# Query-key products of a chunked delta rule, packed by column, with the mask packed by ScalarE

### What does this kernel compute?

```python
q = _l2norm(qkv[:, :, 0]); k = _l2norm(qkv[:, :, 1]); v = qkv[:, :, 2]
alpha = sigmoid(x @ Wg.T + bg); beta = sigmoid(x @ Wb.T + bb)
def step(S, inp):
    q_t, k_t, v_t, a_t, b_t = inp
    Sk = einsum('bhij,bhj->bhi', S, k_t)
    S = a * (S - b * Sk[..., :, None] * k_t[..., None, :]) + b * v_t[..., :, None] * k_t[..., None, :]
    o = einsum('bhij,bhj->bhi', S, q_t)
    return (S, o)
_, outs = lax.scan(step, S0, (qT, kT, vT, aT, bT))
```

### What does the change do?

The products of queries and keys are formed for the pairs with query at or behind key only, 288 columns instead of 512, one GpSimd instruction per key column instead of one per component, in the layout that the factors read. TensorE sums them in two groups (key columns 0 to 2, then 3 to 7). The mask `dmq` is computed without waiting for the VectorE product `gq`, and ScalarE copies it, column by column, into the packed `masks`. `gq` stands before the second solve step instead of behind it. `FACTORS_AFTER` moves one output factor from behind the last transfer term to behind the fifth.

```diff
--- before.py
+++ after.py
@@ -44,7 +44,8 @@
     WARM_H = 1
     WARM_SCORES = 1
     KK_NEAR = 2
-    FACTORS_AFTER = (0, 0, 0, 0, 0, 1, 1, 6)
+    FACTORS_AFTER = (0, 0, 0, 0, 1, 1, 1, 5)
+    QK_NEAR = 3
     assert sum(FACTORS_AFTER) == C
     NO = 4
 
@@ -186,6 +187,8 @@
         s_vch = sem("vector_chain")
         s_pch = sem("pool_chain")
         s_mask = sem("masks")
+        s_dmq = sem("query_masks")
+        s_packed = sem("query_masks_packed")
         s_place = sem("attention_constants")
 
 
@@ -227,7 +230,10 @@
             gm = gb("gm", [P, N, C])
             bgs = gb("bgs", [P, N, C])
             dmq = gb("dmq", [P, N, C, C])
-            am = gb("am", [P, N, C, C])
+            qk_at = [N * sum(C - i for i in range(j)) for j in range(C + 1)]
+            QK = qk_at[C]
+            am = gb("am", [P, QK])
+            masks = gb("masks", [P, QK])
             tmp = gb("tmp", [P, D])
             wz = gb("wz", [P, N, C, R])
             kd = gb("kd", [P, N, C, DH])
@@ -264,6 +270,11 @@
             kkp = tb1[:, TB - DH * PAIRS:TB].rearrange("p (d c) -> p d c", d=DH)
             k_psum = bank(0).rearrange("p (d n i) -> p d n i", d=DH, i=C)
             q_sums = bank(7)[:, 0:L]
+
+            def qk_column(flat, j):
+                return flat[:, qk_at[j]:qk_at[j + 1]].rearrange("p (n i) -> p n i", n=N)
+
+            qkp = amp[:, :, :, :, :].rearrange("p d n i j -> p (d n i j)")[:, 0:DH * QK].rearrange("p (d c) -> p d c", d=DH)
 
             def column(flat, j):
                 return flat[:, pairs_at[j]:pairs_at[j + 1]].rearrange("p (n i) -> p n i", n=N)
@@ -651,22 +662,24 @@
                                bgs[:, :, :].unsqueeze(3).broadcast_to([P, N, C, DH]), ALU.mult).then_inc(s_rhs, 1)
 
             pool.wait_ge(s_qraw, 1)
-            for d in range(DH):
-                pool.tensor_tensor(amp[:, d], q4[:, d].unsqueeze(3).broadcast_to([P, N, C, C]),
-                                   k4[:, d].unsqueeze(2).broadcast_to([P, N, C, C]), ALU.mult).then_inc(s_amp, 1)
-
+            for j in range(C):
+                pool.tensor_tensor(qkp[:, :, qk_at[j]:qk_at[j + 1]].rearrange("p d (n i) -> p d n i", n=N), q4[:, :, :, j:C],
+                                   k4[:, :, :, j:j + 1].broadcast_to([P, DH, N, C - j]), ALU.mult).then_inc(s_amp, 1)
+
+            pool.wait_ge(s_root, 2)
+            pool.tensor_tensor(dmq[:, :, :, :], dm[:, :, :, :], over_rows(roots[:, 1, :]).broadcast_to([P, N, C, C]), ALU.mult).then_inc(s_dmq, 1)
             pool.wait_ge(s_qscaled, 1)
-            link(pool.tensor_tensor(dmq[:, :, :, :], dm[:, :, :, :], over_rows(roots[:, 1, :]).broadcast_to([P, N, C, C]), ALU.mult))
             pool.tensor_tensor(qg[:, :, :, :], q_raw[:, :, :].rearrange(n3, i=C),
                                gq[:, :, :].unsqueeze(3).broadcast_to([P, N, C, DH]), ALU.mult).then_inc(s_qg, 1)
             pool.wait_ge(s_amc, 1)
-            link(pool.tensor_tensor(am[:, :, :, :], am[:, :, :, :], dmq[:, :, :, :], ALU.mult))
+            pool.wait_ge(s_packed, C)
+            link(pool.tensor_tensor(am[:, :], am[:, :], masks[:, :], ALU.mult))
 
 
             for j in range(C):
                 pool.wait_ge(s_wz, j + 1)
                 pool.tensor_tensor(pp[j][:, :, :, :], wz[:, :, j:j + 1, :].broadcast_to([P, N, C - j, R]),
-                                   am[:, :, j:C, j:j + 1].broadcast_to([P, N, C - j, R]), ALU.mult).then_inc(s_pp, 1)
+                                   qk_column(am, j).unsqueeze(3).broadcast_to([P, N, C - j, R]), ALU.mult).then_inc(s_pp, 1)
 
             link(pool.memset(place[:, :, :, :, :], 0.0))
             heads = ident[:, 0:PLACED * 2 * DH].rearrange("p (j g d) -> p j g d", g=2, d=DH)
@@ -799,8 +812,11 @@
             act.activation(roots[:, 1, :], inverse[:, 1, :], ACT.Sqrt).then_inc(s_root, 1)
 
 
+            act.wait_ge(s_dmq, 1)
+            for j in range(C):
+                act.activation(qk_column(masks, j), dmq[:, :, j:C, j], ACT.Copy).then_inc(s_packed, 1)
             act.wait_ge(s_ams, 1)
-            act.activation(am[:, :, :, :].rearrange("p n i j -> p (n i j)"), bank(3), ACT.Copy).then_inc(s_amc, 1)
+            act.activation(am[:, :], bank(3)[:, 0:QK], ACT.Copy).then_inc(s_amc, 1)
 
 
             for f in range(2):
@@ -1078,6 +1094,10 @@
                     half = slice(f * HALF, (f + 1) * HALF)
                     dve.tensor_tensor(tb[:, f, j], wz[:, half, j, :].unsqueeze(2).broadcast_to([P, HALF, DH, R]),
                                       kd_psum[:, half, j, :].unsqueeze(3).broadcast_to([P, HALF, DH, R]), ALU.mult).then_inc(s_tb, 1)
+                if j == 1:
+                    dve.wait_ge(s_root, 2)
+                    link(dve.tensor_tensor(gq[:, :, :], gm[:, :, :], by_chunk(roots[:, 1, :]), ALU.mult))
+                    dve.sem_inc(s_qscaled, 1)
                 if j < C - 1:
                     m = C - 1 - j
                     t4 = solve_tmp[:, 0:N * m * R].rearrange("p (n i r) -> p n i r", n=N, r=R)
@@ -1092,10 +1112,6 @@
                     dve.sem_inc(s_lm, 1)
                     link(dve.reciprocal(inverse[:, 1, :], ss[:, 1, :]))
                     dve.sem_inc(s_inverse, 1)
-                if j == 1:
-                    dve.wait_ge(s_root, 2)
-                    link(dve.tensor_tensor(gq[:, :, :], gm[:, :, :], by_chunk(roots[:, 1, :]), ALU.mult))
-                    dve.sem_inc(s_qscaled, 1)
 
 
             dve.wait_ge(s_tbo, 1)
@@ -1418,9 +1434,10 @@
 
 
             pe.wait_ge(s_vz, 1)
-            for d in range(DH):
-                pe.wait_ge(s_amp, d + 1)
-                last = pe.matmul(bank(3), ident[:, :], amp[:, d].rearrange("p n i j -> p (n i j)"), start=(d == 0), stop=(d == DH - 1), skip_group_check=True)
+            for done, columns in ((QK_NEAR, slice(0, qk_at[QK_NEAR])), (C, slice(qk_at[QK_NEAR], QK))):
+                pe.wait_ge(s_amp, done)
+                for d in range(DH):
+                    last = pe.matmul(bank(3)[:, columns], ident[:, :], qkp[:, d, columns], start=(d == 0), stop=(d == DH - 1), skip_group_check=True)
             last.then_inc(s_ams, 1)
 
             def transfer_term(i):
```

### What did one profiled run look like?

The page is one execution under the profiler, slowest core; times in us unless marked ns, Lnnn a source line. Parts: engine busy times, 40 slices in busy tenths (PEclk is TensorE's granted clock), DMA queues, the critical chain, the costliest instruction groups (busy, mean ns, idle before and its releaser), DMA issues.

```text
span 219.0 us, 3714 instructions; the slowest of 8 cores (213.6 to 219.0 us)
## 1 busy us (share of the span) xinstructions
PE 196.1 (90%) x1296; PEld 131.1 (60%) x1297; DVE 155.9 (71%) x360; ACT 96.8 (44%) x187; POOL 110.3 (50%) x196
## 2 busy tenths in 40 slices
PE   7898999989999959886879999998875999999993
PEld 7737974335798847833223434433332899999992
DVE  5558788995999384075887898877884367862960
ACT  4476201001211052165457988789685553433320
POOL 2512793999699990000055766756563377350000
PEclk9997589999999996599997999999999799999999
DMA  5400000000000000112752611112010600003301
GB/s 97 123 0 3 1 0 0 1 0 3 0 0 0 3 0 0 53 46 77 197 89 60 222 35 49 48 48 52 1 52 2 179 16 0 0 4 98 94 9 40
DMA packets 10994, 9.32 MB, mean 43 GB/s; under 512 B 1328, under 2 KB 9408, under 8 KB 10976
## 3 DMA queue, kind: packets, MB, share of 16 engines
q1 hardware_dynamic: 10688, 8.69, 15.1%
q10 hardware_dynamic: 288, 0.39, 0.6%
HBM read 7.82 MB, written 1.26 MB: 41 GB/s over the span
## 4 chain that ended last, share of the span: by engine, by line
PE 48%; DVE 34%; DMA 6%; issue 6%; ACT 4%; POOL 1%; DVEq 0%; ACTq 0%; SPq 0%; POOLq 0%
PE psum L1616 6%; PE psum L1576 5%; PE psum L1681 4%; DVE sh L1109 4%; DVE sprod L1107 3%; DVE tb L1079 3%; DVE negm L1192 3%; DMA wmod_sb<-wmod 3%; PE psum L1601 3%; PE psum L1645 2%; PE psum L1391 2%; PE psum L1646 2%; PE psum L1647 2%; PE psum L1432 2%; DVE wz L1086 2%
## 5 line engine op out<-in xcount | busy, mean ns | idle before, releaser
L1192 DVE TENSOR_REDUCE negm<-psum 128x1 f32<-128x512 f32 x64 | 41.1, 685 | 7.8 <-PE psum L1576 5.9
L886 ACT ACTIVATE ex<-psum 128x1024 f32<-128x1024 f32 x32 | 32.8, 1024 | 9.9 <-PE psum L1601 9.6
L1645 PE MATMUL psum<-h_hi,w_hi 128*128 128x256 f32 x72 | 26.3, 365 | 0.0
L924 ACT ACTIVATE ex<-psum 128x256 f32<-128x256 f32 x36 | 13.7, 382 | 22.7 <-PE psum L1647 22.7
L1295 DVE TENSOR_TENSOR hid<-psum,ex 128x256 f32<-128x256 f32 x36 | 14.7, 421 | 12.6 <-ACT ex L924 12.2
L1576 PE MATMUL psum<-ks,qs 64*128 64x512 bf16 x64 | 22.7, 398 | 0.8 <-DVE ks L1183 0.4
L1616 PE MATMUL psum<-ex,v_ext 128*32 128x256 f32 x256 | 21.3, 406 | 0.0
L1646 PE MATMUL psum<-h_hi,w_lo 128*128 128x256 f32 x72 | 20.8, 289 | 0.0
L1681 PE MATMUL psum<-hid,w_down 128*128 128x256 f32 x72 | 20.5, 382 | 0.3 <-DVE hid L1302 0.3
L1647 PE MATMUL psum<-h_lo,w_hi 128*128 128x256 f32 x72 | 20.7, 288 | 0.0
L685 POOL TENSOR_TENSOR amp<-py,sh 128x1024 f32<-128x1024 f32 x7 | 17.6, 2546 | 2.2 <-ACT py L815 2.2
(11 more groups left out here) (265 smaller groups left out, 398.8 us busy)
## 6 DMA issues: line engine op xcount, KB each, us to landing
w_raw<-w_experts SPq DMA_DIRECT2D x9, 256.0 KB, 2.6
w_down<-w_experts SPq DMA_DIRECT2D x1, 1152.0 KB, 7.7
cb_first<-combine_rows SPq DMA_DIRECT2D x8, 128.0 KB, 3.0
ex<-combine_rows SPq DMA_DIRECT2D x8, 128.0 KB, 3.1
score_rows<-parts SPq DMA_DIRECT2D x2, 240.0 KB, 2.6
qs<-score_rows SPq DMA_DIRECT2D x2, 240.0 KB, 4.6
ks<-score_rows SPq DMA_DIRECT2D x2, 240.0 KB, 5.8
wmod_sb<-wmod ACTq DMA_DIRECT2D x1, 384.0 KB, 6.0
```

What stands on the lines that cost most here:

```text
L886: act.activation(ex[:, n % NX], psum[:, 3 + 2 * (n % 2):5 + 2 * (n % 2), :], ACT.Exp, scale=SCALE).then_inc(s_ex, 1)
L1192: dve.tensor_reduce(negm[:, w % 2, i // 2, i % 2:i % 2 + 1], ring_bank(u), AX, ALU.max, negate=True).then_inc(s_rel_dve, 1)
L1645: pe.matmul(dst, w_hi[:, e, columns], rhs_hi, start=start, stop=False, skip_group_check=True)
```

### How fast was the old version?

| | |
|---|---|
| median of 3 runs | 222.32 us (220.88 to 224.0) |
| profiled execution | 220.76 us |
| its span on the slowest core (core 2) | 219.0 us |
| spans of the 8 cores | 213.6 to 219.0 us |
| mean granted TensorE clock of the 8 cores | 0.938 (core 2) to 0.976 |
| busy: PE / DVE / ACT / POOL | 196.1 / 155.9 / 96.8 / 110.3 us |
| chain that ended last | PE 48%, DVE 34%, DMA 6%, issue 6%, ACT 4%, POOL 1% |

### What was predicted before the run?

VectorE's solve and transfer products were taken to set the pace until 51.3 us, TensorE following. Gains of 0.51 us idle plus most of a further wait, 0.73 us together, gave 222.3 - 0.7 = 221.6 us, range 219.8 to 223.2.

### What happened to the run time?

Run time went down by 0.6%.

The changed kernel takes 220.44 us (median of 20 runs, 219.17 to 221.71) against 221.63 us for the kernel before (20 runs, 220.21 to 224.0). The ratio is 0.994, with a 95% interval of 0.9911 to 0.9969: faster by 0.3 to 0.9%, that is 0.7 to 2.0 us. The chip has a second, slower state in some executions: ratios, intervals and comparisons at equal clock leave these out, medians do not, so a ratio need not be that of the medians.

What follows compares the result with a forecast made beforehand.

Steps and rivals of the forecast that it cites:

- TensorE catches up anyway, so faster sums only make it wait longer: Query-key stage: TensorE, caught up by 44 us, waits for VectorE's transfer products; little of the 3 us saved lies on the path.
- The moved factor is worth 0.73 us: Around the row at 46.61 us: one earlier output factor fills 0.51 us idle and hides most of a further wait inside.
- The last transfer term itself gains only about 0.1 us: End of TensorE's transfer terms: the last ends almost where it did, perhaps 0.1 us earlier, since the factor's time comes back.
- The gain reaches the end through GpSimd's sixth output product: Product ending at 72.26 us releases TensorE's sums and the segment ends, so some 0.7 us reach the kernel's end.
- GpSimd's packed products take 4.6 us, TensorE's sums 4.0 us: Query-key products: 288 of 512 columns remain, so sums fall from 7.04 to about 4.0 us, products from 8.25 to 4.6.
- The risk: TensorE's clock falls in the new pauses: Pauses over 1 us between 37 and 46 us slow later TensorE work, adding some 5 us: 227 us; slower by over 2%: 0.03.

### Why was the prediction right?

The forecast was 221.6 us, 0.7 us below the 222.3 us of before, with no clear gain or loss; measured were 220.44 against 221.63 us, a ratio of 0.994 (0.9911 to 0.9969). The 222.3 us were the median of three runs; over 20 runs the kernel before takes 0.7 us less, so more than half of the 1.2 us between forecast and result comes from the starting point.

The main cause is the order of TensorE's instructions, not the packing. A transfer term is TensorE's sum of VectorE's transfer products of one column; the stage is counted from VectorE's first transfer product to its product with `row_mask`, which takes up the segment ends. Moving one output factor from behind the last transfer term to behind the fifth, alone and in the unpacked kernel, gave the whole gain of the stage: the segment ends started after 46.80 us, as in the changed kernel (46.81), against 47.57 us in the kernel before. Packing with the old order gave nothing there: 47.58 us. The moved factor fills a pause of 0.51 us in which TensorE waited for VectorE's sixth pair of transfer products, and hides a further 0.26 us inside that term, which takes 1.72 instead of 1.98 us. That the order also carries the device time is less firm: the times of the slowest core do not tell the two parts apart, and an estimate from the spans of all cores at equal granted clock gives 0.8 us to the order alone and 0.3 us to the packing alone, each give or take about 0.4 us.

Step by step:

- *TensorE catches up anyway, so faster sums only make it wait longer.* Right. The sums of query-key products fell from 7.04 to 4.56 us, and TensorE then paused 0.32, 1.04 and 0.78 us before later transfer terms, each time for VectorE, whose pace had not changed (its fourth and fifth pairs of transfer products start 2.76 us apart in both kernels).
- *The moved factor is worth 0.73 us (0.51 of pause and 0.22 inside the row).* Right: GpSimd's run of output products starts 28.03 us behind the first transfer product, 28.79 before, 0.76 us less.
- *The last transfer term itself gains only about 0.1 us.* Right: ScalarE's first copy behind it starts 0.12 us earlier (24.32 against 24.44 us).
- *The gain reaches the end through GpSimd's sixth output product.* Right as far as the stage goes: the chain of waits still holds that product, TensorE's sums of it and the segment ends, and these start 0.76 us earlier. They moved with GpSimd's run, which works through its seven products without a pause, and not with VectorE's states, which begin only 0.12 us earlier. On the device the centre of the interval, 1.3 us, is larger than 0.76 us, which lies inside it. The remaining 0.5 us are not explained by anything in the traces, and need not be real. Three cores at the same mean clock of 0.968, none with a clock drop between 76 and 93 us, took 139.5 us (before), 137.6 and 139.3 us (both changed) from the segment ends to their end, so cores differ by more than what is left.
- *GpSimd's packed products take 4.6 us, TensorE's sums 4.0 us.* Mis-sized: 6.07 and 4.56 us. The estimate scaled by elements or columns, but eight ever shorter instructions don't shrink that way: of GpSimd's the one of 512 elements took 1.16 us, that of 64 took 0.41 us. It cost nothing, as TensorE waited only 0.34 us for them, off the path.
- *The risk: TensorE's clock falls in the new pauses, those over 1 us.* It did not come in the changed kernel: behind a pause of 1.04 us the granted clock stayed at 1.00, and so it did on all 8 cores from 36 to 48 us. The danger was real all the same. In the unpacked kernel with output factors from the third transfer term on, TensorE waited 2.06 us for GpSimd on one core, the clock then read 0.58 from 44 to 46 us, and the next transfer term took 3.50 us instead of 1.88; from 48 us on, TensorE working without a pause, it read 1.00 again. The Trainium skill, page "TensorE: Matmul & The Clock Gate", Part 1, section "What's actually happening", says that the throttled state is the default and that activity releases it. The granted clock falling behind the pause and returning under work agrees.

What the packing did buy is room. With it GpSimd has its first factor product early enough for TensorE to take output factors from behind the third transfer term on. With that order the segment ends came after 45.70 us, 1.1 us below the changed kernel, while the same order without packing gave 48.65 us, later than before (48.21 us on the best core, whose clock did not fall). The device time of the packed one was 219.36 us in the median of 6 runs, with an interval for its ratio to the kernel before (0.9838 to 1.0024) that does not prove a gain.

### What carries over to other kernels?

When work is taken from an engine that already waits for another, look where its next waits are: the time comes back only if the order of its instructions puts other ready work into them. A change that packs work and also moves an instruction should be split before it is judged; here the one moved output factor carried all of the stage's gain, and the packing only allowed a better order that was not used. Where device times of the slowest core scatter by 1 to 2%, times between two rows of the same core tell such parts apart to a few hundredths of a microsecond.

### What did the runs show of the hardware?

Most of the spread of the cores goes with TensorE's clock, at equal work: over the 48 cores of six runs of the kernel before, a straight line of the span on the mean granted clock accounts for 87% of the variance. In the profile of the kernel before, core 0 and core 2 reach the segment ends at 75.73 and 75.95 us, and both pause about 1.85 us at 82 us. Behind it the one keeps its clock and the other doesn't. Groups of instructions from 75 to 93 us by shape, core 0 (first fence) and core 2 (second; line, instruction, count, busy us and mean ns):

```profile
L1517 PE MATMUL psum<-tb 128*128 128x64 f32 x14 | 1.7, 271 | 0.0
...
L1509 PE MATMUL psum<-x_tok,ident 128*128 128x256 f32 x4 | 1.1, 405 | 0.0
```

```profile
L1517 PE MATMUL psum<-tb 128*128 128x64 f32 x14 | 3.1, 413 | 0.0
...
L1509 PE MATMUL psum<-x_tok,ident 128*128 128x256 f32 x4 | 2.1, 674 | 0.0
```

The same matmuls are busy nearly twice as long, and the copy behind them starts at 87.42 us on core 0 and 90.34 us on core 2, 2.7 us of delay at equal work. The granted clock from 76 to 93 us was 1.00 and 0.72; from 84 to 93 us core 2 had 0.50, the lower of the two levels (1.2 GHz, against 2.4 GHz on core 0). Four of eight cores lost their clock there before, six of eight in the profiled run of the changed kernel.

GpSimd's multiplication of 512 elements took 1.07 us in the mean of eight in the unpacked layout and 1.16 us in the packed one. The largest and the smallest of the packed ones, in the changed kernel (the last figures are busy us and mean ns):

```profile
L666 POOL TENSOR_TENSOR amp<-q_raw,k_raw 128x512 f32<-128x512 f32 x1 | 1.2, 1162 | 0.0
...
L666 POOL TENSOR_TENSOR amp<-q_raw,k_raw 128x64 f32<-128x64 f32 x1 | 0.4, 413 | 0.0
```

By a straight line through these two, an estimate, some 0.3 us of each instruction doesn't depend on its size.
